# Second layer of a transformer block: routing weights as broadcast tiles through DRAM, and a new order of TensorE's work in two steps of attention

### Which function is being tuned?

```python
# attention of layer 1: 16 heads of 16; softmax part and linear memory part, mixed by a gate
scores = jnp.einsum('bhqd,bhkd->bhqk', q, k) * scale
attn = jnp.einsum('bhqk,bhkd->bhqd', jax.nn.softmax(scores, axis=-1), v)
combined = g * mem_out + (1.0 - g) * attn
# experts of layer 1: 8 experts of width 176, two chosen for each token
top_w, sel = jax.lax.top_k(x_flat @ gate_w.T, 2)
top_w = jax.nn.softmax(top_w, axis=-1)
tw = jnp.zeros((n, E)).at[tok_ids, sel].add(top_w)
g = jnp.einsum('nd,efd->enf', x_flat, gate_proj)
u = jnp.einsum('nd,efd->enf', x_flat, up_proj)
h = jax.nn.silu(g) * u
eo = jnp.einsum('enf,edf->end', h, down_proj)
out = jnp.einsum('end,ne->nd', eo, tw)
```

### Which lines change?

In two consecutive steps of the attention the tensor engine's work is written in a new order, with the value products between the scores, and the two transposes of a group fall into one step. In the experts the product `weights` is gone. The transposed weights (unsplit) are written to DRAM once, and each chunk's 128 rows come back as a tile in SBUF, every row the weights of its expert for all tokens (one or two broadcast loads for a chunk, in a ring of three). VectorE multiplies by this tile; its loop and that of the DMA queue are now written out. The diff, cut to its core:

```diff
-            for n in range(SLOTS):
+            for n in range(0, SLOTS, 2):
                 if n < TILES:
-                    order += [("score", 2 * n), ("score", 2 * n + 1)]
-                if max_quad(n) is not None:
-                    order.append(("max", max_quad(n)))
+                    order += [("score", y) for y in range(2 * n, 2 * n + 4)]
+                if max_quad(n + 1) is not None:
+                    order.append(("max", max_quad(n + 1)))
                 if z_quad(n, Z_TURN) is not None:
                     order.append(("z", z_quad(n, Z_TURN)))
...
-            def score(x):
-
+            def score(y):
+
+                x, j = y // 2, y % 2
                 g, i = x // QT, x % QT
-                if i == 0:
+                if i == 0 and j == 0:
                     pe.wait_ge(s_pairs[g % PAIR_RING], 96 * (g // PAIR_RING + 1))
-                for j in range(2):
-                    rows = slice(64 * j, 64 * j + 3 * DH1)
-                    turn_free(pe, "score", 2 * x + j)
-                    nc.tensor.matmul(turn_bank("score", 2 * x + j)[:, :], pairs[rows, g % PAIR_RING, 0, i * P:(i + 1) * P],
-                                     pairs[rows, g % PAIR_RING, 1, :], start=True, stop=True).then_inc(s_score1, 1)
...
-            for n in range(SLOTS):
-                if n == LAG_T:
+            for n in range(0, SLOTS, 2):
+                t = n - LAG_T
+                if n == LAG_T - 1:
                     pe.wait_ge(s_mem, STEPS)
                     pe.wait_ge(s_k_rows, 4)
                     pe.wait_ge(s_lg, 1)
-                if LAG_T <= n < TILES + LAG_T:
-                    turned(n - LAG_T)
+                if 0 <= t < TILES:
+                    turned(t)
                 if n < TILES:
-                    score(n)
-                if max_quad(n) is not None:
-                    turn_max(max_quad(n))
+                    score(2 * n)
+                    score(2 * n + 1)
+                if product_tiles(n) is not None:
+                    value_products(product_tiles(n))
+                if n < TILES:
+                    score(2 * n + 2)
+                if 0 <= t + 1 < TILES:
+                    turned(t + 1)
+                if n < TILES:
+                    score(2 * n + 3)
+                if max_quad(n + 1) is not None:
+                    turn_max(max_quad(n + 1))
                 if z_quad(n, Z_TURN) is not None:
                     turn_z(z_quad(n, Z_TURN))
-                if product_tiles(n) is not None:
-                    value_products(product_tiles(n))
                 if n == 0:
                     pe.wait_ge(s_rope, 2 * CHUNKS)
                     pe.wait_ge(s_mem, KC)
                     l1_turn_keys(pe, 1)
-                if n == 3:
+                if n == 2:
                     l1_memory(pe, 1)
                 if 4 <= n < 4 + NT:
                     mix1_logits(pe, n - 4)
+                    mix1_logits(pe, n - 3)
...
-                q = z_quad(n, Z_TURN)
+                q = z_quad(n - 1, Z_TURN)
...
+        weights1 = f(layout(rarena, M0_END + 3 * TOKENS, skip=(M0_END,), weights=(3, TOKENS))["weights"])
+        routed1 = nc.dram_tensor("routed1", [E1, TOKENS], F32).ap()
+        s_routed1 = sem("s_routed1")
+        s_weights1 = [sem(f"s_weights1_{k}") for k in range(3)]
+
+        def weight_parts(c):
+
+            first, last = P * c // F1, (P * c + P - 1) // F1
+            return [(e, max(0, F1 * e - P * c), min(P, F1 * (e + 1) - P * c)) for e in range(first, last + 1)]
+
+        def weights_loaded(c):
+
+            return 16 * sum(len(weight_parts(k)) for k in range(c % 3, c + 1, 3))
...
+        def weights_load(sp, c):
+
+            if c >= 3:
+                sp.wait_ge(s_hid1, 2 * (c - 2))
+            for e, low, high in weight_parts(c):
+                sp.dma_start(weights1[low:high, c % 3, :],
+                             routed1[e:e + 1, :].broadcast_to((high - low, TOKENS))).then_inc(s_weights1[c % 3], 16)
+
         def mix1_loads(sp):
-            with sp.Fori(1, FC) as c:
+            for k in range(3):
+                chunk_load(sp, k, 1)
+            sp.wait_ge(s_wT1, 2)
+            sp.dma_start(routed1, L1d["wT"][0:E1, :]).then_inc(s_routed1, 16)
+            sp.wait_ge(s_routed1, 16)
+            for c in range(3):
+                weights_load(sp, c)
+            for c in range(2, FC):
                 for k in range(3):
                     chunk_load(sp, k, c)
+                if c + 1 < FC:
+                    weights_load(sp, c + 1)
...
-        def weights(n, x, c, first=False):
-            nc.tensor.wait_ge(s_pick2, c + 1)
-            if not (first and x == 0):
-                nc.tensor.wait_ge(s_hid1, n)
-            nc.tensor.matmul(bank[2][:, :], M1["pick"][0:2 * E1, :], M1["wT"][0:2 * E1, x * SEQ:(x + 1) * SEQ],
-                             start=True, stop=True).then_inc(s_ex1, 1)
...
-            pe.wait_ge(s_wT1, 2)
-            weights(0, 0, 0, first=True)
             gate_up(1, 1, 0, first=True)
-            weights(1, 1, 0, first=True)
             back(0, 0, 0)
             with pe.Fori(1, FC) as c:
                 gate_up(2 * c, 0, c)
-                weights(2 * c, 0, c)
                 back(2 * c - 1, 1, c - 1)
                 gate_up(2 * c + 1, 1, c)
-                weights(2 * c + 1, 1, c)
                 back(2 * c, 0, c)
             back(2 * FC - 1, 1, FC - 1)
...
-                dve.wait_ge(s_ex1, n + 1)
                 dve.wait_ge(s_prod1, n + 1)
+                dve.wait_ge(s_weights1[n // 2 % 3], weights_loaded(n // 2))
                 if not first:
                     dve.wait_ge(s_hid1_lo, n - 1)
-                nc.vector.tensor_tensor(D1["hid"][:, x, :], bank[2][:, :], D1["prod"][:, x, :], ALU.mult).then_inc(s_hid1, 1)
-
-            dve.wait_ge(s_m1_raw, 16)
-            pick(0)
+                nc.vector.tensor_tensor(D1["hid"][:, x, :], weights1[:, n // 2 % 3, x * SEQ:(x + 1) * SEQ],
+                                        D1["prod"][:, x, :], ALU.mult).then_inc(s_hid1, 1)
```

More of the change, by code:

```diff
@@ L1149, in program @@
         LAG_MAX, LAG_T = 9, 13
-        SLOTS = TILES + LAG_T + 4
+        SLOTS = TILES + LAG_T + 5
         turned_bank = (psum[:, 3:5, :], psum[:, 5:7, :])
@@ L1257, in turned @@
                 mm.then_inc(s_turned1, 1)
-            def score(x):
+            def score(y):
+                x, j = y // 2, y % 2
                 g, i = x // QT, x % QT
-                if i == 0:
+                if i == 0 and j == 0:
                     pe.wait_ge(s_pairs[g % PAIR_RING], 96 * (g // PAIR_RING + 1))
-                for j in range(2):
-                    rows = slice(64 * j, 64 * j + 3 * DH1)
-                    turn_free(pe, "score", 2 * x + j)
-                    nc.tensor.matmul(turn_bank("score", 2 * x + j)[:, :], pairs[rows, g % PAIR_RING, 0, i * P:(i + 1) * P],
-                                     pairs[rows, g % PAIR_RING, 1, :], start=True, stop=True).then_inc(s_score1, 1)
+                rows = slice(64 * j, 64 * j + 3 * DH1)
+                turn_free(pe, "score", y)
+                nc.tensor.matmul(turn_bank("score", y)[:, :], pairs[rows, g % PAIR_RING, 0, i * P:(i + 1) * P],
+                                 pairs[rows, g % PAIR_RING, 1, :], start=True, stop=True).then_inc(s_score1, 1)
             def turn_max(q):
@@ L1371, in l1_attend_vector @@
                     mix1_fill(dve)
-                if n == NT + 4:
+                if n == NT + 3:
                     mix1_logits_out(dve)
@@ L1499, in program @@
         L1d = layout(farena, FWORDS, skip=(2048 + 1536 + 1024 + 136 + 16 + 512 + 2048 + 1024 + 1024 + 544 + 2048,),
-                     pick=(FC, P), logit=(NT, 16), found=(NT, 8), wanted=(NT, 8), left=(NT, 16), w=(NT, E1), total=(NT,),
-                     gates=(2, HEADS1), inv_att=(STEPS, QT, HM))
+                     logit=(NT, 16), found=(NT, 8), wanted=(NT, 8), left=(NT, 16), w=(NT, E1), total=(NT,),
+                     gates=(2, HEADS1), inv_att=(STEPS, QT, HM), wT=(TOKENS,))
         D1 = layout(farena, FWORDS, silu=(2, SEQ), prod=(2, SEQ), hid=(2, SEQ))
         M1 = layout(rarena, M0_END, chunk_hi=(3, KC * P), chunk_lo=(3, KC * P), router_hi=(KC, E1),
-                    router_lo=(KC, E1), pick=(P,), w_split=(NT, 2 * E1), wT=(TOKENS,), hid_hi=(2, SEQ), hid_lo=(2, SEQ))
-        (s_m1_raw, s_m1_tmp, s_m1_router, s_logit1, s_lg, s_route1, s_ex1, s_exd1, s_split1, s_wT1_ps, s_wT1, s_pick2, s_gate1,
+                    router_lo=(KC, E1), hid_hi=(2, SEQ), hid_lo=(2, SEQ))
+        weights1 = f(layout(rarena, M0_END + 3 * TOKENS, skip=(M0_END,), weights=(3, TOKENS))["weights"])
[7 more added lines that the diff above has]
+            return 16 * sum(len(weight_parts(k)) for k in range(c % 3, c + 1, 3))
+        (s_m1_tmp, s_m1_router, s_logit1, s_lg, s_route1, s_exd1, s_split1, s_wT1_ps, s_wT1, s_gate1,
          s_up1, s_silu1, s_prod1, s_hid1, s_hid1_hi, s_hid1_lo, s_back1) = (sem(n) for n in (
```

(48 more changed lines are left out.)

### What does the profiler show before the change?

How to read it: one execution, slowest core, us unless ns; L and a number is a source line. 1 busy time by engine, 2 the same in 40 slices (tenths; PEclk the granted TensorE clock), 3 DMA queues, 4 the chain that set the end, 5 groups by cost and what they waited for, 6 DMA issues and landing times.

```text
span 761.7 us, 12818 instructions
## 1 busy us (share of the span) xinstructions
PE 700.8 (92%) x3809; PEld 539.1 (71%) x3812; DVE 473.1 (62%) x1163; ACT 371.1 (49%) x770; POOL 320.9 (42%) x399
## 2 busy tenths in 40 slices
PE   3989999999999999999999996799989978999996
PEld 2678888889888888989776665765333327677775
DVE  6567566675767577674657857976878836333333
ACT  2566465564656466562546652803666671122221
POOL 4656572466426483343224471802000001466663
PEclk9999999999999999999999998965999998999999
DMA  6101010011003000000055610351342000011111
GB/s 218 43 14 38 19 56 1 1 43 58 14 1 100 6 1 0 0 0 1 4 198 190 204 63 0 56 96 41 57 71 44 1 21 1 20 41 40 40 41 61
DMA packets 22421, 36.28 MB, mean 48 GB/s; under 512 B 5697, under 2 KB 12609, under 8 KB 22369
## 3 DMA queue, kind: packets, MB, share of 16 engines
q1 hardware_dynamic: 22368, 35.70, 17.0%
HBM read 28.21 MB, written 1.11 MB: 38 GB/s over the span
## 4 chain that ended last, share of the span: by engine, by line
PE 59%; issue 13%; DVE 11%; POOL 8%; ACT 5%; DMA 1%; SPq 1%; POOLq 0%; DVEq 0%; ACTq 0%
PE bank L332 8%; PE bank L1591 7%; PE bank L1639 5%; PE bank L684 4%; PE bank L1287 3%; PE bank L1267 3%; DVE farena L1365 3%; PE bank L294 2%; DVE bank L406 2%; PE bank L263 2%; PE bank L1255 2%; PE bank L676 2%; ACT rarena L384 2%; PE bank L677 2%; POOL farena L499 2%
## 5 line engine op out<-in xcount | busy, mean ns | idle before, releaser
L499 POOL TENSOR_TENSOR farena<-farena,small 128x128 f32<-128x128 f32 (+3 forms) x128 | 91.4, 720 | 171.2 <-DVE small L427 168.8
L361 ACT ACTIVATE farena<-bank,small 128x128 f32<-128x128 f32 (+3 forms) x128 | 67.6, 528 | 108.9 <-DVE small L406 108.1
L1365 DVE TENSOR_REDUCE farena<-bank 128x1 f32<-128x512 f32 x128 | 80.3, 684 | 25.9 <-PE bank L1267 25.8
L332 PE MATMUL bank<-xnT_hi,rarena 128*128 128x512 f32 x256 | 82.9, 406 | 1.5 <-DVE xnT_lo L125 1.4
L1338 ACT ACTIVATE farena<-bank 128x1024 f32<-128x1024 f32 x64 | 62.6, 1021 | 34.4 <-PE bank L1255 34.4
L354 ACT ACTIVATE rarena<-bank 128x512 fp32r<-128x512 f32 (+3 forms) x128 | 55.7, 435 | 39.0 <-PE bank L294 38.7
L413 DVE TENSOR_TENSOR rarena<-bank,rarena 128x512 fp32r<-128x512 f32 (+3 forms) x128 | 62.2, 486 | 5.0 <-ACT rarena L354 4.4
L406 DVE CUSTOM_DVE_ANT_0 bank<-bank,mask 128x128 f32<-128x128 f32 (+3 forms) x128 | 62.9, 491 | 1.3 <-PE bank L310 0.6
L438 DVE SCALAR_TENSOR_TENSOR rarena<-bank,small,rarena 128x512 fp32r<-128x512 f32 x64 | 47.7, 745 | 21.2 <-ACT rarena L384 21.2
L294 PE MATMUL bank<-ident,farena 128*128 128x128 f32 x320 | 56.5, 275 | 0.0
L1747 DVE TENSOR_TENSOR farena<-bank,farena 128x512 f32<-128x512 f32 x22 | 15.2, 691 | 65.4 <-PE bank L1591 65.4
(11 more groups left out here) (211 smaller groups left out, 1824.6 us busy)
## 6 DMA issues: line engine op xcount, KB each, us to landing
rarena<-routed SPq DMA_DIRECT2D x16, 512.0 KB, 3.8
rarena<-rarena SPq DMA_DIRECT2D x96, 64.0 KB, 2.3
farena<-in_m_chunk SPq DMA_DIRECT2D x33, 128.0 KB, 2.0
farena<-in_w_qk SPq DMA_DIRECT2D x16, 256.0 KB, 2.7
farena<-in_m_expert SPq DMA_DIRECT2D x16, 192.0 KB, 2.7
farena<-in_w_v SPq DMA_DIRECT2D x4, 512.0 KB, 3.2
farena<-in_w_o SPq DMA_DIRECT2D x4, 512.0 KB, 3.3
X<-in_x SPq DMA_DIRECT2D x2, 512.0 KB, 4.6
```

What stands on the lines that cost most here:

```text
L332: mm = nc.tensor.matmul(out, lhs, rhs, start=(m == 0), stop=(m == len(terms) - 1))
L361: nc.scalar.activation(prob[:, uu % 4, tri(i):tri(i) + w], score_bank[i % 2][:, 0:w], ACT.Exp, bias=neg_max[:, i:i + 1], scale=-1.0, accum ...
L499: nc.gpsimd.tensor_tensor(p, p, row_inv[:, uu % 2, i:i + 1].broadcast_to((P, (i + 1) * P)), ALU.mult).then_inc(s_prob, 1)
L1365: nc.vector.tensor_reduce(L1b["row_max"][:, q % 2, i, 2 * (n // QT % 2) + j:2 * (n // QT % 2) + j + 1], turn_bank("score", 2 * n + j), X_AXIS,
```

### How long did it take before?

| | us |
|---|---|
| median of 3 runs | 764.81 (763.0 to 766.83) |
| the profiled execution, own time | 763.58 |
| its span in the trace | 761.7 |
| TensorE busy (matmul) | 700.8 (92%) |
| VectorE / ScalarE / GpSimd busy | 473.1 / 371.1 / 320.9 |
| second attention, steps with both kinds of scores | about 523 to 609 |
| expert loop | about 652 to 757 |

### Did it help?

Faster: a run takes 1.2% less time than it did.

| | before | after |
|---|---|---|
| median, us | 764.84 (763.0 to 766.83, 4 runs) | 755.37 (753.14 to 759.61, 4 runs) |
| ratio | | 0.9879, 95% interval 0.9847 to 0.9911 |
| profiled execution, own time / span | 763.58 / 761.7 | 759.61 / 757.8 |
| mean granted TensorE clock in it | 0.964 | 0.950 |

The gain is 9.5 us, or 1.2%. The profiled execution of after is the slowest of its four; the others had spans of 751.3 to 754.0 us and a mean granted clock of 0.959 to 0.961. So its spacings are used, stretch by stretch, and not its total. The interval of the ratio is 1.5% to 0.9%, so the gain is 7 to 12 us.

A forecast was written before the change was run, and what follows sets the result against it. In the attention TensorE and VectorE hold up each other, neither full; in the expert loop TensorE is the limit. 764.8 less 10 (attention) less 5 (experts) gave 750 us, range 743 to 758.

The forecast's parts named there:

- 10 in the attention: Attention: 11 us of VectorE's idle time saved, less 0.2 us in each of some six groups, leaves about 10 us.
- 5 in the experts: Experts: 6.8 us saved by dropping the product with the weights, less 1.5 us of new wait, leaves about 5 us.
- the idle time of a pair that the change can remove: Attention, pair of steps: VectorE's idle 0.44 us of 2.93 goes, over some 25 pairs 11 us.
- a wait at the start of the experts: Start of the experts: weights go to DRAM and return before the first product, estimated 1.5 us of new wait.
- the change puts the products between the second and third score: Attention: value products move to where VectorE still has filled banks; TensorE's extra cost stays below VectorE's 2.48 us.
- about 2.5 us: Attention: expected time of a pair of steps after the change, down from 2.93 us.
- The limit itself: Attention: VectorE's four row maxima take 2.48 us of each pair of steps.
- The shared step of the two transposes: Attention: maximum and z turn together take two of three banks, priced as 0.2 us lost in each of some six groups.
- the product with the weights would save its 0.42 us: Expert loop: 0.42 us saved per half step, about 0.2 where GpSimd's low part is awaited; 11 times both, 6.8 us.

### Why the prediction held in its range and missed in its reasons

The forecast was 750 us with a range of 743 to 758; 755.37 was measured, 9.5 us gained where 15 had been forecast (10 in the attention, 5 in the experts). That it fell in the range is in part luck, as errors of both signs met: the idle time of a pair that the change can remove was put almost twice too high, and two losses were not foreseen; against them, a gain had been booked as a cost, and a wait at the start of the experts cost nothing.

**The main cause.** The largest part of the gain, nearly two thirds, is one swap in the attention: after the value products TensorE issues a score before a turned product, so VectorE gets its next bank 0.24 us sooner. The kernel before with that swap alone took 758.52 us against 764.73, 6.2 us less. The changed kernel with the swap undone took 760.98 us, with the old period of 2.93 us for a pair of steps. The rest is the expert loop, 9.20 us a chunk instead of 9.56 (3.6 us by the trace; 5.0 us, interval 3.4 to 6.7, with that part of the change alone). From the attention's last addition to the end the profiled executions took 110.6 us before and 107.1 after. The other parts of the new order in the attention are a gain and a loss that nearly cancel: that order as a whole, with the experts as before, gave 5.65 us.

**The step that failed in the attention: "the change puts the products between the second and third score".** They had stood between two pairs of scores before, as the loop's odd steps begin where the even ones end; the swap is new. Written out as a cycle, the old order was products, turned, score, score, turned, score, score; the new one is products, score, turned, score, turned, score, score. So not the whole idle time of 0.44 us per pair was up for removal but the 0.24 us of one turned product (the scores computed the other way, before the exponential); 0.20 stayed. In the traces a group of eight steps, four pairs, fell from 13.13 to 12.18 us by the swap alone. 25 x 0.24 = 6.0 us, and the forecast had 25 x 0.44 = 11. That a pair would fall to "about 2.5 us" was therefore wrong too: it fell to 2.69. The limit itself was read rightly, since VectorE's four reductions hold 2.48 of each pair.

**The shared step of the two transposes** (of maxima and of results) was priced as a cost of 0.2 us per group of eight steps. It is a gain: 11.80 us a group, against 12.18 with the swap alone and the transposes in two steps; with the swap undone and the transposes in one step a group took 12.6 us against 13.1. From the first to the last copy of turned results the attention took 82.7 us before, 78.1 with the swap alone and 74.0 with the whole new order and the experts as before. Of the 4.1 us beyond the swap 1.6 lie in four full groups; the other 2.5 lie at the attention's end, where the runs don't separate the shared step from the rest of the order.

**A term that was missing** took much of this back. The new loop handles two steps at a time, so at the start of the attention the router products of two tiles follow four scores in a row. With three banks the fourth score waits, and VectorE then idles for 2.46 and 3.21 us. The stretch from the first score to the first exponential grew from 28.8 us (495.21 to 524.03) to 30.6, and to 31.1 with the whole new order and the experts as before; with the router products spread again it was 27.7 us and the kernel took 752.85 us. So the bunching costs 1.8 to 2.3 us in these two traces against the order before, and 2.9 against the spread order. What is left of the 4.1 us after this loss can't be seen in the times: the attention's whole order gave 5.65 us (interval 3.1 to 6.4) and the swap alone 6.2 (4.9 to 7.9).

**The expert loop.** That the product with the weights would save its 0.42 us, and only half as much where GpSimd's low part ends last, was sound: with VectorE's second multiplication reading a PSUM bank, a chunk took 8.84 us, 0.72 less than before, where 0.62 had been forecast. What failed is that the replacement was taken to be free. VectorE's multiplication now has both operands in SBUF. Where it meets GpSimd's work there it ends 0.55 us after GpSimd's running instruction (1.19 us instead of 0.69), and GpSimd's next one waits for it (1.06 instead of 0.61). TensorE then waits for the split of the up weights. This takes 0.36 us back in each chunk, half of the saving. The Trainium skill ("SBUF — State Buffer", "Who interferes with whom") says that a VectorE instruction with two SBUF inputs contends with a GpSimd instruction that reads SBUF, by a lock that one holds while the other stops; the two pairs of durations agree, and so does their return to 0.69 and 0.61 us once one operand comes from PSUM. The same section says that DMA does not contend with engines, and here the loads went on without any effect.

**The start of the experts** was priced at 1.5 us and cost none. The first product back came 5.55 us after the end of the attention's last addition (650.71 to 656.26), against 5.66 before (651.11 to 656.77). VectorE did wait for the tile, to 653.51, 2.8 us after that addition against 1.6 for the old product. But ScalarE computes the second half's SiLU before the first half's high part, and without the first weight product and the gap of 0.42 us ahead of it that SiLU starts 0.6 us earlier (2.5 us after the addition instead of 3.1), so that the high part starts at 3.5 us in place of 3.6.

**The granted clock.** In the profiled execution of after the clock was 0.50 from 511 to 545, in that of before from 508 to 532. At 0.50 a pair of steps took 4.13 us (539.67 to 543.80) instead of 2.69. TensorE showed 4.00 us busy in each of the four stretches of 4 us from 528 to 544; the last of them:

```profile
540.00:544.00 4.00, 4.00 (x18) 1.47 (x18) 2.57 (x4) 1.94 (x2) 0.00 (x0) 0.50 0.23 36
```

From 511 to 545 no wait of TensorE before a product was longer than 0.47 us. (Windows view, changed kernel: stretch, its length, busy time with counts of PE, PEld, DVE, ACT, POOL, then granted clock, DMA share, GB/s.) Over the profiled executions the rise came at about 532 and 533 with the old order, at 538 with the swap alone, at 541 with the swap undone, at 530 with the router products spread, and with the whole new order at 534, 545 and 548. Whether the new order delays it, or chance does, was not tried and stays open. The 10 us more at 0.50 in this stretch of the profiled execution of after (2.4 pairs of 4.13 us, 1.4 us longer each, some 3.5 us by this estimate) are one reason why it shows a gain of only 4.0 us while the median shows 9.5.

### What carries over to other kernels?

Write a software-pipelined loop out as one cycle, across the border of its steps, before saying what a new order moves; here the border hid that only one instruction changed places, and that it was worth about 6 us. After a long block on the feeding engine, issue first what the bottleneck engine waits for. When a product is replaced by a tile in SBUF, look at what the reader's other operand is and whether GpSimd is at work at the same time; and when two steps are fused, look at everything else that is hung on these steps.

### What did the runs show of the hardware?

- A VectorE tensor_tensor of 128 x 512 float32 took 0.69 us with one operand in a PSUM bank or with both in SBUF and GpSimd idle, and 1.19 us where a GpSimd instruction of 0.73 us had started 0.09 us before it. At the start of the experts it took 1.37 us where a GpSimd instruction of 1.26 us had started 0.43 us before it. In both cases VectorE's ended 0.54 or 0.55 us after GpSimd's, whose own time had not grown: the wait is for the running instruction as a whole, not a shared rate.
- Broadcast loads of 512 KB a chunk, in one or two parts (97 GB/s in the loop against 41 in the kernel before), left GpSimd's 0.61 and VectorE's 0.69 us unchanged.
- TensorE showed 4.00 us busy of 4 in four stretches in a row, from 528 to 544, at a granted clock of 0.50, without the clock rising; the work there was the attention's mix of products over 48, 49 and 128 rows. What holds the clock down in it these runs don't tell.
